# Attention with position and row maximum carried in the last channel, heads in pairs, transposed tiles, and the causal half zeroed on GpSimd

### What does this kernel compute?

```python
# 128 sequences of 200 tokens, 64 channels; two filter + feed-forward layers come first (h)
h = h + attn(layernorm(h), Wq, Wk, Wv, Wo, bo)        # the part that changes
h = h + experts(layernorm(h), ...)                    # unchanged

def attn(x, Wq, Wk, Wv, Wo, bo):                      # 8 heads of 32
    q, k, v = heads(x @ Wq), heads(x @ Wk), heads(x @ Wv)
    wei = einsum('bhtd,bhsd->bhts', q, k) / sqrt(32)
    wei = wei + slope[h] * (s - t)                    # ALiBi, slope 2^-(h+1)
    wei = where(s <= t, wei, -inf)                    # causal
    wei = softmax(wei, -1)
    return einsum('bhts,bhsd->bhtd', wei, v).merge_heads() @ Wo + bo
```

### What was edited?

The layer norm writes each tile twice side by side, with channel 63 replaced: by the position (0 to 199) in the first copy and by 1 in the second. The weights lose the row of channel 63 (subtracted from the others), and that row of the folded matrix carries the slope. The low copy's last row of the projection takes the negated row maximum by DMA. So both bias tables go, and with them one matmul in each slot of the key side; the query side adds a plain causal mask to the two diagonal blocks only. The key side has no mask: GpSimd zeroes the diagonal blocks' wrong half after the exponential. A step has 8 slots; a slot of the query side is one head of both sequences, one of the key side is two heads of one sequence, each filling both of its two buffers, and maximum, exponential, logarithm and division each take two at once. The key side is 3 slots behind, and both weighings of a unit are in its output stage. Tiles are turned by a transpose of the doubled tile, and turned back by two transposes. The root of the layer norm goes from GpSimd to ScalarE.

```diff
-KEY_LAG = 5
-WHOLE = 10
+PAIR_LAG = 3
 # set-up
-act_loads += [(g.table_cols[0:T, par, b], d.table_cols) for par in range(2) for b in range(2)]   # and table_rows
+dve.tensor_tensor(staged[0][:], staged[0][:], v_last[:], ALU.subtract)      # likewise for Wq and Wk, by head
+pool.affine_select(last_row[:], slopes[:], ...)
+dve.tensor_copy(g.w_a[:, :, C - 1::C], last_row[:])
 # attention
-xn = sb("xn", [T, 2, PAIR, C])
-probs = sb("probs", [T, 8, 4 * T])
-slots = 2 * NH
+xn = sb("xn", [T, 2, PAIR, 2, C])
+probs = sb("probs", [T, 2 * NH, 4 * T])
+slots = NH
 # GpSimd
-pool.wait_ge(probs_done, 16 * unit(stage).n + i + 1)
-pool.tensor_tensor(probs[:, i % 8, 3 * T:4 * T], probs[:, i % 8, T:S], probs[:, i % 8, S:3 * T], ALU.add)
+now, before = key_pair(p, has), pair_before(p, has)
+if now:
+    pool.wait_ge(probs_done, 8 * unit(now[0]).n + now[1] + 1)
+if before:
+    pool.wait_ge(select_done, ...)
+    pool.tensor_tensor(blocks(j)[:, :, 3], blocks(j)[:, :, 1], blocks(j)[:, :, 2], ALU.add)   # 100 x 200
+if now:
+    diagonal = blocks(now[1])[:, :, 0:3:2]                                                    # 100 x 400
+    pool.affine_select(diagonal, diagonal, pattern=[[0, 2], [0, 2], [1, T]],
+                       compare_op=ALU.is_ge, fill=0.0, base=0, channel_multiplier=-1)
 # ScalarE
-act.wait_ge(score_full, 16 * u.n + i + 1)
-act.activation(probs[:, i % 8, 0:3 * T], score_ps[:, i % 2, 0:3 * T], ACT.Exp)
+act.wait_ge(score_full, 8 * u.n + j + 1)
+act.activation(probs[:, 2 * j:2 * j + 2, 0:3 * T], score_ps[:, :, 0:3 * T], ACT.Exp)
 # VectorE
-dve.tensor_reduce(block_max[:, s % 2, s // 2, :], max_ps[:, s % 2, 0:3 * T]..., AX.X, ALU.max)
+dve.tensor_reduce(block_max[:, :, p, :], max_ps[:, :, 0:3 * T]..., AX.X, ALU.max)
 # TensorE
-mm = turn_twice(pe, proj[:, 1, j * T:(j + 1) * T], xn[:, n.parity, j, :], g)
+mm = pe.transpose(misc[:, j * T:(j + 1) * T], xn[:, n.parity, j]..., g.ident[0:T, 0:T])
 def query_rows(h):
-    if m >= 2 or later(2, 1):
-        pe.wait_ge(max_done, 16 * a.n + m - 1)
-    pe.matmul(out, g.ident_ones[0:T, :], g.table_rows[:, h, :], start=True, stop=False)
+    if h or later(2, 1):
+        pe.wait_ge(max_done, 8 * a.n + h)
+    for q in range(2):
+        pe.matmul(max_ps[:, q, 0:3 * T]...[:, 0:3:2], g.ident_ones[0:T, :], bcast(mask[:]...), ...)
 def key_rows(stage, j):
-    if i >= 2 or later(stage, 1):
-        pe.wait_ge(probs_done, 16 * u.n + i - 1)
-    pe.matmul(out, g.ident_ones[:], g.table_cols[:, u.parity, q, h, :], start=True, stop=False)
+    if j or later(stage, 1):
+        pe.wait_ge(probs_done, 8 * u.n + j)
+    for k in range(2):        # two heads: 200 and 100 columns, x1 and x2 each, as before
+        ...
-pe.matmul(back_ps[:, j, :], y[:, j * T:(j + 1) * T], g.fold[:, 0, :], start=True, stop=True)      # 4 a unit
+pe.transpose(misc[0:T, j * 2 * C:(j + 1) * 2 * C], y[:, j * T:(j + 1) * T], g.ident[:])           # 2 a unit
+# order of a slot p: key_rows, weigh(0) at p=0 and weigh(1) at p=4, turn_maxima at 0, turn at 1,
+# values at 3 and 5, out_project at 7, then the next head's project, query_rows, turn_back at 7
```

More of the change, by code:

```diff
@@ L399, in _ @@
                 ln.setup(pool, set_up)
+                for h in range(NH):
+                    pool.memset(slopes[:, h, :], WS * 2.0 ** -(h + 1)).then_inc(slopes_done, 1)
                 pool.wait_ge(set_up, 7)
+                pool.wait_ge(slopes_done, NH)
+                pool.affine_select(last_row[:], slopes[:], pattern=[[0, NH], [0, 2]], compare_op=ALU.is_ge, fill=0.0,
+                                   base=1 - 2 * C, channel_multiplier=1).then_inc(last_row_done, 1)
                 pool.wait_ge(ids_in, 16)
@@ L815, in both, with key_pair, pair_before, projection @@
             return slice(b * S, (b + 1) * S)
[L817 to L826, removed]
+        def key_pair(p, has):
+            stage, j = (3, p - PAIR_LAG) if p >= PAIR_LAG else (4, p - PAIR_LAG + slots)
+            return (stage, j) if has(stage, units) else None
+        def pair_before(p, has):
+            stage, j = (4, p + slots - PAIR_LAG - 1) if p <= PAIR_LAG else (3, p - PAIR_LAG - 1)
+            return (stage, j) if has(stage, units) else None
+        def projection(p, has):
+            stage, h = (2, p + 1) if p + 1 < slots else (1, 0)
             return (stage, h) if has(stage, units) else None
-        whole = [(WHOLE, 3, 0), (WHOLE + 4, 3, 1), (WHOLE - 8, 4, 2), (WHOLE - 4, 4, 3)]
+        def blocks(pair):
+            return probs[:, 2 * pair:2 * pair + 2, :].rearrange("p h (k t) -> p h k t", t=T)
         with nc.Block() as block:
@@ L834, in _ @@
             def _(pool):
-                ln.setup(pool, set_up)
-                pool.memset(row_max[:], 0.0).then_inc(set_up, 1)
-                pool.wait_ge(set_up, 3)
-                def step(unit, has, later):
-                    for s in range(slots):
-                        if late(s, KEY_LAG, has):
-                            stage, i = late(s, KEY_LAG, has)
-                            pool.wait_ge(probs_done, 16 * unit(stage).n + i + 1)
[L845 to L849, removed]
+                pool.memset(eps[:], 1e-5).then_inc(set_up, 1)
@@ new lines, in step @@
+                def step(unit, has, later):
+                    for p in range(slots):
+                        now, before = key_pair(p, has), pair_before(p, has)
+                        if now:
+                            pool.wait_ge(probs_done, 8 * unit(now[0]).n + now[1] + 1)
+                        if before:
+                            stage, j = before
+                            pool.wait_ge(select_done, 8 * unit(stage).n + j + 1)
+                            pool.tensor_tensor(blocks(j)[:, :, 3], blocks(j)[:, :, 1], blocks(j)[:, :, 2], ALU.add)\
+                                .then_inc(blocks_added, 1)
+                        if now:
+                            diagonal = blocks(now[1])[:, :, 0:3:2]
+                            pool.affine_select(diagonal, diagonal, pattern=[[0, 2], [0, 2], [1, T]],
+                                               compare_op=ALU.is_ge, fill=0.0, base=0, channel_multiplier=-1)\
+                                .then_inc(select_done, 1)
@@ L890, in step @@
[L890 to L918, removed]
-                                    act.wait_ge(heads_done, 4 * u.n + q - 1)
-                                act.activation(inv_sum[:, q % 2], log_sum[:, q % 2], ACT.Exp, scale=-1.0)\
-                                   .then_inc(inv_done, 1)
@@ L922, in step @@
[L922 to L930 removed]
+                                act.wait_ge(score_full, 8 * u.n - 11 + h // 2)
@@ L935, in _, with divide @@
             def _(dve):
+                dve.wait_ge(placed, 2)
                 def step(unit, has, later):
                     f, n, a, b, c = (unit(k) for k in range(5))
-                    for s in range(slots):
-                        if s == 0 and has(3, units):
-                            dve.wait_ge(max_done, 16 * b.n + 16)
+                    def divide(q):
+                        dve.wait_ge(inv_done, 2 * c.n + q + 1)
+                        if q == 0 and later(4, 1):
+                            dve.wait_ge(y_full, c.n)
+                        dve.tensor_tensor(heads_out[:, :, both(q)], pv_ps[:, :, 0:S], inv_sum[:], ALU.mult)\
+                           .then_inc(heads_done, 1)
+                    for p in range(slots):
+                        if p == 0 and has(3, units):
+                            dve.wait_ge(max_done, 8 * b.n + 8)
@@ L956, in step @@
-                        if projection(s, has):
-                            stage, h = projection(s, has)
+                        if p == 2 and has(1, units):
+                            dve.wait_ge(x1_done, n + 1)
+                            dve.tensor_tensor(x2[:, n.way], misc[:, 0:PT], x1[:, n.way], ALU.subtract).then_inc(x2_done, 1)
+                        if p == 2 and has(4, units):
+                            divide(0)
+                        if p == 3 and has(0, units):
+                            x = of_tiles(g.x, f, PAIR)
+                            if later(0, 1):
+                                dve.wait_ge(centred, f.n)
+                            dve.tensor_reduce(sums[:], x, AX.X, ALU.add).then_inc(summed, 1)
+                            dve.wait_ge(summed, f + 1)
+                            if later(0, 2):
+                                dve.wait_ge(xn_done, f - 1)
+                            dve.scalar_tensor_tensor(out=centered[:, f.parity], in0=bcast(sums[:].unsqueeze(2), [T, PAIR, C]),
+                                                     scalar=-1.0 / C, in1=x, op0=ALU.mult, op1=ALU.add).then_inc(centred, 1)
@@ new lines, in step @@
+                        if p == 5 and has(0, units):
+                            dve.wait_ge(squared_done, f + 1)
+                            if later(0, 2):
+                                dve.wait_ge(log_var_done, f - 1)
```

(90 more changed lines are left out.)

250 lines of the change are left out of this document (147 added, 103 removed).

### What does the profiler show before the change?

The page is one execution under the profiler, slowest core; times in us unless marked ns, Lnnn a source line. Parts: engine busy times, 40 slices in busy tenths (PEclk is TensorE's granted clock), DMA queues, the critical chain, the costliest instruction groups (busy, mean ns, idle before and its releaser), DMA issues. The chain is left out here.

```text
span 3553.3 us, 88316 instructions
## 1 busy us (share of the span) xinstructions
PE 2966.0 (83%) x28561; PEld 2089.4 (59%) x28561; DVE 2285.6 (64%) x5376; ACT 1634.5 (46%) x3895; POOL 1679.9 (47%) x2294
## 2 busy tenths in 40 slices
PE   1000398898879999999999999999799999999998
PEld 1000374476447777777777777777555555555555
DVE  2444317823867766666666766667477777777776
ACT  0000016613655666666666666666433333333333
POOL 4777407812862333333333333333256666665666
PEclk9999999999989999999999999999899999999999
DMA  3000110010000000000000000000166666666665
GB/s 85 18 18 18 25 43 1 0 33 18 0 0 2 3 4 3 3 3 3 4 4 3 3 4 3 4 4 3 52 218 228 223 221 216 224 221 226 217 218 195
DMA packets 100177, 246.16 MB, mean 69 GB/s; under 512 B 47834, under 2 KB 63779, under 8 KB 99804
## 3 DMA queue, kind: packets, MB, share of 16 engines
q1 hardware_dynamic: 87882, 231.54, 18.8%
q0 software_dynamic: 8192, 6.63, 1.0%
q10 hardware_dynamic: 3730, 3.26, 0.4%
HBM read 232.31 MB, written 8.40 MB: 68 GB/s over the span
## 5 line engine op out<-in xcount | busy, mean ns | idle before, releaser
L845 POOL TENSOR_TENSOR a_probs<-a_probs 100x100 f32<-100x100 f32 x1024 | 402.9, 396 | 981.2 <-ACT a_probs L889 981.1
L953 DVE TENSOR_REDUCE a_block_max<-a_max_ps 100x3 f32<-100x300 f32 x1024 | 474.4, 467 | 331.3 <-PE a_max_ps L1040 319.8
L1224 POOL TENSOR_TENSOR m_weighted<-m_weighted,m_gate_bc 128x400 f32<-128x400 f32 x384 | 430.5, 1127 | 403.9 <-ACT m_weighted L1309 403.9
L889 ACT ACTIVATE a_probs<-a_score_ps 100x300 f32<-100x300 f32 x1024 | 422.5, 420 | 266.6 <-PE a_score_ps L1062 253.5
L1371 DVE SCALAR_TENSOR_TENSOR m_weighted<-m_h,moe_neg_b,m_gate_bc 128x400 f32<-128x400 f32 x640 | 392.0, 630 | 220.8 <-PE m_h L1492 217.9
L506 PE MATMUL conv<-x_stream,circulant 100*100 (+1 forms) x1024 | 224.1, 396 | 350.5 <-PEq L258 343.9
L1492 PE MATMUL m_h<-m_xt,moe_w_pairs 64*128 64x400 f32 x2048 | 457.5, 536 | 0.6
L1309 ACT ACTIVATE m_weighted<-m_h,moe_b_sb 128x400 f32<-128x400 f32 x384 | 227.5, 593 | 444.3 <-PE m_h L1492 444.2
L506 PEld LDWEIGHTS conv<-x_stream,circulant 100*100 100x100 f32 x1024 | 189.2, 187 | 384.8 <-issue 350.8
L1511 PE MATMUL m_y_ps<-m_weighted,moe_w_sb 128*64 128x200 f32 x4096 | 399.6, 337 | 0.0
L1060 PE MATMUL a_score_ps<-a_gs,a_x 128*100 128x200 f16 x2048 | 398.0, 253 | 0.0
(11 more groups left out here) (172 smaller groups left out, 5585.8 us busy)
## 6 DMA issues: line engine op xcount, KB each, us to landing
m_gate_bc<-gate_dram SPq DMA_DIRECT2D x256, 800.0 KB, 4.2
circulant<-kernels SPq DMA_DIRECT2D x32, 312.5 KB
out<-m_result SPq DMA_DIRECT2D x64, 100.0 KB
found<-in_item_emb,index POOLq DMA_INDIRECT x256, 2.5
table_cols_sb<-in_table_cols ACTq DMA_DIRECT2D x4, 468.8 KB
gate_dram<-m_gate_rows SPq DMA_DIRECT2D x64, 25.0 KB, 3.9
table_cols_sb<-a_max_rows SPq DMA_DIRECT2D x64, 9.4 KB, 1.9
moe_w_sb<-in_w SPq DMA_DIRECT2D x1, 512.0 KB
```

The source lines that it names most:

```text
L845: pool.tensor_tensor(probs[:, i % 8, 3 * T:4 * T], probs[:, i % 8, T:S], probs[:, i % 8, S:3 * T], ALU.add).then_inc(blocks_added, 1)
L889: act.activation(probs[:, i % 8, 0:3 * T], score_ps[:, i % 2, 0:3 * T], ACT.Exp).then_inc(probs_done, 1)
L953: dve.tensor_reduce(block_max[:, s % 2, s // 2, :], max_ps[:, s % 2, 0:3 * T].rearrange("p (k t) -> p k t", k=3), AX.X, ALU.max).then_inc( ...
L1224: pool.tensor_tensor(weighted[:, e % 8], weighted[:, e % 8], gate_bc[:, e], ALU.mult)\
```

### What were the times without the change?

| what | value |
|---|---|
| time, median of 3 | 3554.32 us |
| the profiled execution's own time | 3555.11 us |
| its span in the profile | 3553.3 us |
| busy in the span: PE / DVE / ACT / POOL | 2966.0 / 2285.6 / 1634.5 / 1679.9 us |
| first and last matmul into a_pv_ps (unit 0 to unit 63) | 1092.2 and 2537.1 us |
| exponential L889, 100x300, x1024 | 420 ns each |
| low half L961, 64x400, x512 | 577 ns each |
| turn of a unit, L86: 16 matmuls at 1811.55, the next group begins | 1812.39 us |
| turn back, L1102: 8 matmuls at 1805.58, the next group begins | 1806.34 us |
| first half of a weighing, L1076, at 1804.60, the sums L1083 begin | 1805.13 us |
| sums L1083, the next group begins | 1805.58 us |

### What was expected?

The prediction took TensorE to set attention's pace before the change; with less matmul work and some waiting left, a unit falls 3.25 us to 19.4, saving 208 us over 64 units: 3346 us, range 3270 to 3460.

### What happened to the run time?

Run time went down by 1.2%.

The changed kernel takes 3513.77 us (median of 4 runs, 3512.86 to 3518.25), against 3556.03 us for the kernel before (median of 4 runs, 3553.0 to 3560.87). The ratio is 0.9882, with a 95% interval of 0.9865 to 0.9900: 42 us faster, where 208 were forecast. The profiled execution took 3514.39 us, its span is 3512.6 us.

What follows compares the result with a forecast made beforehand.

Steps and rivals of the forecast that it cites:

- TensorE's own saving: Attention on TensorE: dropped key table, smaller query table and cheaper turning save 3.7 us a unit, leaving matmuls needing about 16.8.
- I put the unit at 19.4 us: Attention, one unit: 19.4 us instead of about 22.65, 3.25 less, giving 208 us over 64 units.
- the uneven slots: Attention slots: those with a weighing long on TensorE, those with norm and division long on VectorE, about 2.4 us.
- a pair makes TensorE wait for the slot just before: Score and maximum buffers, filled and emptied as one: TensorE waits for the preceding slot's exponential and maximum; no separate size given.
- the 22.65 us a unit: Attention before the change: average time of a unit, from 1092.2 to 2537.1 us over 63.8 units.
- VectorE as the limit of the slots with norm and division: Attention slots with norm and division: VectorE takes about 2.4 us there, against TensorE's 1.3 to 1.8.
- The 15.9 us of VectorE a unit: VectorE in attention: its 15.9 us a unit before the change was to fall only to about 15.
- The estimate of 0.79 us for a double maximum: VectorE in attention: eight maxima of 600 elements at 0.79 us each replace sixteen at 0.467.
- longer norm: VectorE in attention: a longer norm counted within the fall to about 15 us a unit, without a size of its own.
- The way to the other side: GpSimd in attention: a 2.4 us select would make it need 24.3 us a unit, time about 3660; slower had chance 0.11.
- The set-up: Set-up of the kernel: its time was to stay within a few us.

### Why was the prediction right in direction and wrong in size?

The main cause: in the changed attention the work goes round one ring of waits over TensorE, ScalarE and VectorE. A plain step of the loop (one unit, no jump back) takes 21.13 us, of which TensorE has 11.3, ScalarE 4.1 and VectorE 5.3. Taking 3.7 us of matmuls a unit out of the kernel, and pairing the heads, shortened the plain step by only 1.04 us, from 22.17. On top, the jump back of the loop, once in four units, costs more than before. Against 208 us forecast stand 42 measured. Of the missing 167 (by the two profiles), 139 are in the plain steps (2.21 us each, 63 of them), 31 in the jumps and 9 in the drain; start and set-up gave 15 back.

- **TensorE's own saving** (3.7 us a unit: tables, mask, transposes, so that its matmuls alone would need 16.8) was read rightly. TensorE is busy 585 of 700 us, before 669, and by the distance between starts its matmuls come to about 16.6 us a unit. (The 16.8 are 20.5 less 3.7. The busy time of 668.70 in 700 us is 21.6 a unit; it counts the ends of the records too, so 20.5 is the price by starts.) But it was taken for granted that in the kernel before a microsecond less on TensorE is a microsecond less of time. It isn't: that kernel without its key table, 2.1 us of matmuls a unit, had a plain step 1.39 us shorter and took 102 us less, not 134. The mirror, that cost put back in the changed kernel, lengthened the step by 1.27 us and the time by 88.
- **"I put the unit at 19.4 us"** is the step that failed. It set the busy time of each engine side by side and named the uneven slots, and its own slot times went up to 2.4 us, but it never followed one wait to the next around a whole step. It was 3.25 us off the average; for the plain step that means 22.17 - 3.25 = 18.92 us, and 21.13 were measured. Of the missing 2.21 us two things are shown. ScalarE's logarithm and exponential for the inverse of the softmax sums stand ahead of the high fp16 part of the projection that VectorE and TensorE wait for; behind it, with nothing taken away, the plain step was 0.68 us shorter and the kernel took 3468.21 us, 46 less. And handing buffers over in pairs costs: one by one, with more and shorter operations, the step was 0.56 us shorter and the kernel took 3475.45 us, 38 less. The prediction did say that a pair makes TensorE wait for the slot just before; it was right, and undervalued. With both undone and the loop written out the step is 20.02 us, so 1.1 us a step, some 70 us of time, stays open. Where TensorE still stands is before the query rows, which wait for VectorE's low part and maximum: by the waits view 125.0 us in 700 in the changed kernel, 4.0 us a unit, and 77.6 us in 600 with the three undone, 2.6 us a unit. No run tested what those are worth.
- **The jump of the loop** was left out. It was inside the 22.65 us a unit that the prediction began with, since those were an average, and was tacitly thought to stay or to shrink with the rest. Over all steps but the first and the last it grew from 46 to 74 us: TensorE stops for 3.0 to 3.6 us instead of 2.1 to 2.6, and then a whole weighing (the probabilities times the values, and their sums) runs at a granted clock of 0.50 (3.5 us behind the jump at 1799.67 and 2.9 to 3.5 behind every one, not 1.84). With the loop of the changed kernel written out it took 3438.63 us (one run), 75 less. What makes the stop itself longer isn't known.
- **VectorE as the limit of the slots with norm and division** (2.4 us) was right by the row, 2.5 and 2.4 us from one maximum to the next, and for the division it was right as a cause too: from 1808.73 to 1812.63 VectorE is on the ring without a gap, with the division in it. What it did not show is what could be gained there. With the division and the centring moved to slots where VectorE was idle, the kernel took 3509.26 us, 4.5 less and within the spread of the runs, and the plain step was 21.07: the centring was not on the ring, and the division in its new place waits 0.70 us for the inverse and holds up the low part. The 15.9 us of VectorE a unit, from which the forecast went down to 15, are the busy time of one plain step (15.94); by the 700 us they are 15.6. The estimate of 0.79 us for a double maximum was met by 783 ns.
- **The norm's product** was one "longer norm" in the sum: it writes twice as much and takes 914 ns in the median of 64, not 425, and 683 ns at the shortest. At 1822.96 it runs for 0.91 us, while GpSimd's selection beside it takes 0.99 instead of 0.54:

```profile
1822.96 0.91 DVE L1023 TENSOR_TENSOR a_xn<-a_centered,a_rstd 100x504 f32<-100x504 f32 x1
...
1823.28 0.99 POOL L870 TENSOR_SCALAR_AFFINE_SELECT a_probs<-a_probs 100x400 f32<-100x400 f32 x1
```

  The Trainium skill, "SBUF — State Buffer", section "SBUF: two separate sides", says that a VectorE operation with two SBUF inputs and a GpSimd operation that reads SBUF exclude each other on a shared pair of ports; the two rows agree with that.
- **The way to the other side**, a GpSimd too slow, did not come: the selection over 400 elements took 600 ns, not the estimated 1.1 us and far from 2.4.
- **The set-up** was to stay within a few us; it became 10.4 us shorter.

The changed kernel with jump, order on ScalarE and pairs undone together took 3365.17 us. That this lies 19 us from the 3346 forecast is in part luck: about 46 us of it are the cost of the jump that the kernel before had too, and that the forecast kept. Without the jumps on either side the forecast is still missed by the 1.1 us a step named above.

The Trainium skill, "Perfetto Trace Analysis", section "Optimizing Scalar/DVE Operations", advises that where ScalarE or VectorE are not saturated but cause bubbles elsewhere, breaking up instructions may finish work sooner. The run in which buffers were handed over one by one agrees: it has twice as many maxima and exponentials, half as long in elements, and took 38 us less.

### What carries over to other kernels?

When an engine is taken out of the lead, the new time is not the busy time of the next engine. Follow one wait to the next through a whole step, across slots and engines, until you are back where you began; only what lies on that ring can be gained, and only until another path is the longest (1.2 us taken from two slots shortened the step by 0.68 here). The quickest gain may be to let an engine first do what another waits for (46 us here, nothing removed). Work moved from a full slot to an idle one gains nothing if it was not on the ring, or if in its new place it waits for something late and stands ahead of what others wait for (4.5 us here for two such moves). Read the plain step and the step with the loop's jump apart: an average over both hides a cost that a change can raise.

### What did the runs show of the hardware?

- Back to back, two operations of 100x300 on PSUM take 0.85 us on VectorE and 0.73 on ScalarE, where one alone has a row of 0.467 and 0.42 us; one operation of 100x600 takes 0.783 and 0.670. Merging two into one saved only 0.07 and 0.06 us.
- GpSimd's selection over 100x400 takes 600 ns in the mean in the changed kernel (one in eight, beside VectorE's product of the norm, takes 990, most of the others 543) and 544 with the three edits together, less than its addition of two inputs over 100x200 (607 ns).
- A jump back in a loop of four units stops TensorE for 2.1 to 2.6 us in the kernel before and 3.0 to 3.6 us in the changed one, and the granted clock of the 4 us behind one of each was 0.66 and 0.50. With no jump in attention all steps between the first and the last took 21.0 to 21.2 us.
